# LayerNorm averages outside the attentions: the two channel halves added on GpSimd, then one product with the averaging matrix

**Profiler page.** How to read it: one execution, slowest core, us unless ns; L and a number is a source line. 1 busy time by engine, 2 the same in 40 slices (tenths; PEclk the granted TensorE clock), 3 DMA queues, 4 the chain that set the end, 5 groups by cost and what they waited for, 6 DMA issues and landing times. The chain is left out here.

```text
span 5280.9 us, 68238 instructions
## 1 busy us (share of the span) xinstructions
PE 4956.4 (94%) x23980; PEld 3048.0 (58%) x23980; DVE 3436.4 (65%) x5185; ACT 2365.3 (45%) x5308; POOL 2889.6 (55%) x1512
## 2 busy tenths in 40 slices
PE   8899999999999999999999789799996898989799
PEld 4466666666666666666666344577774555555455
DVE  3478788888878888888888455455544444454484
ACT  3255555555555555555555322144442333333332
POOL 0089889898999889898888611166660000000000
PEclk9899999999999999999999888899998999999899
DMA  6611111111111112111110355612201000000101
GB/s 227 215 42 43 32 34 48 43 31 41 39 46 43 26 39 47 42 33 41 39 46 16 77 144 177 161 43 54 71 16 63 24 24 11 19 18 12 56 4 54
DMA packets 229621, 295.69 MB, mean 56 GB/s; under 512 B 83194, under 2 KB 212798, under 8 KB 221766
## 3 DMA queue, kind: packets, MB, share of 16 engines
q1 hardware_dynamic: 227832, 289.45, 19.8%
q10 hardware_dynamic: 1488, 2.40, 0.2%
HBM read 177.91 MB, written 113.87 MB: 55 GB/s over the span
## 5 line engine op out<-in xcount | busy, mean ns | idle before, releaser
L694 POOL TENSOR_TENSOR diff_run_pool<-diff_run_pool,diff_probs 128x768 f32<-128x768 f32 x1053 | 2094.0, 1989 | 231.0 <-ACT diff_probs L522 107.6
L598 DVE TENSOR_REDUCE diff_maxes<-diff_max 128x1 f32<-128x512 f32 (+1 forms) x2880 | 1618.9, 627 | 462.2 <-PE diff_max L424 462.1
L522 ACT ACTIVATE diff_probs<-diff_ring 128x384 f32<-128x384 f32 x3456 | 1388.8, 506 | 842.4 <-PE diff_ring L413 813.9
L449 PE MATMUL diff_out_ps<-diff_probs,diff_vs 128*64 128x384 f32 x6912 | 1242.3, 495 | 0.0
L424 PE MATMUL diff_max<-diff_ks,diff_qs 96*128 96x512 f32 (+1 forms) x2880 | 1161.1, 405 | 33.1 <-DMA diff_ks<-qk_hi 20.5
L413 PE MATMUL diff_ring<-diff_qs,diff_ks 97*128 97x384 f32 x3456 | 984.7, 339 | 1.4 <-ACT diff_qs L529 0.4
L424 PEld LDWEIGHTS diff_max<-diff_ks,diff_qs 96*128 96x128 f32 x2880 | 546.0, 190 | 424.8 <-issue 311.9
L449 PEld LDWEIGHTS diff_out_ps<-diff_probs,diff_vs 128*64 128x64 f32 x6912 | 445.2, 136 | 504.3 <-issue 312.0
L413 PEld LDWEIGHTS diff_ring<-diff_qs,diff_ks 97*128 97x128 f32 x3456 | 653.5, 189 | 96.0 <-ACT diff_probs L522 4.5
L2095 POOL MEMSET ffn_before<- 128x128 f32 x1 | 0.2, 205 | 969.0 <-POOLq L1514 969.0
L1348 DVE TENSOR_REDUCE causal_maxes<-causal_max 128x2 f32<-128x768 f32 (+2 forms) x252 | 219.8, 873 | 260.6 <-PE causal_max L1220 175.0
(11 more groups left out here) (237 smaller groups left out, 5924.0 us busy)
## 6 DMA issues: line engine op xcount, KB each, us to landing
qk_hi<-proj_hi SPq DMA_DIRECT2D x12, 1536.0 KB, 5.8
qk_lo<-proj_lo SPq DMA_DIRECT2D x12, 1536.0 KB, 9.6
diff_qs<-qk_hi SPq DMA_DIRECT2D x64, 288.0 KB, 4.4
o_rows<-diff_normed SPq DMA_DIRECT2D x96, 192.0 KB, 1.9
diff_recip<-row_factors SPq DMA_DIRECT2D x190, 96.0 KB, 2.8
diff_ks<-qk_hi SPq DMA_DIRECT2D x62, 288.0 KB, 6.0
v_rows<-proj_vst SPq DMA_DIRECT2D x12, 768.0 KB, 7.6
diff_qs<-qk_lo SPq DMA_DIRECT2D x32, 288.0 KB, 5.3
```

Of the source, the lines that this page charges most:

```text
L449: mm = pe.matmul(out_ps[VD * j:VD * (j + 1), 0:w], vs[n % 2][:, g, j, :], probs[g % PBUF][:, j, 0:w], start=g == 0, stop=g == STEPS - 1, t ...
L522: act.activation(probs[g % PBUF][:, j, 0:w], ring[at % BANKS][:, 0:w], ACT.Exp, scale=SCALE).then_inc(s_taken, 1)
L598: dve.tensor_reduce(maxes[q % 2][:, j, s:s + 1, h], max_ps[u % MAX_BANKS][:, 0:w], AX.X, ALU.max).then_inc(s_red, 1)
L694: pool.tensor_tensor(to[:, :, 0:w], acc[:, :, 0:w], probs[g % PBUF][:, :, 0:w], ALU.add).then_inc(s_accp, 1)
```

**Starting point.**

- time, median of 3 runs: 5287.49 us (5284.23 to 5287.9)
- span of the profiled execution: 5280.9 us
- TensorE matmul busy: 4956.4 us, 94%
- VectorE busy: 3436.4 us, 65%
- ScalarE busy: 2365.3 us, 45%
- GpSimd busy: 2889.6 us, 55%
- recurrence stage, 4250 to 4400 us of the span: TensorE 133.79 us busy, VectorE 71.92, ScalarE 50.70, GpSimd 0.00; granted clock 0.98

**Reference program.**

```python
def reference(x, ...):                     # x: 2 x 256 channels x 48 x 48, T = 2304 tokens
    # layer 0: differential attention, 8 heads, then RMS norm per head and a projection
    x = x + _L0_conv_ref(_gn(x), ...)
    # layer 1
    t = _to_tokens(x)
    t = t + _L1_attn_ref(_ln_t(t), ...)
    t = t + _L1_ffn_ref(_ln_t(t), ...)
    return _from_tokens(t, x)

def _ln_t(v, eps=1e-5):
    m = jnp.mean(v, axis=-1, keepdims=True)
    s = jnp.var(v, axis=-1, keepdims=True)
    return (v - m) / jnp.sqrt(s + eps)

def _L1_attn_ref(x, ...):
    ...
    attn_out = attn_out @ o_w + o_b                              # causal attention, 4 heads
    parallel_repr = layer_norm(x + attn_out, ln1_g, ln1_b)
    seq = linear_recurrence(parallel_repr, ...)                  # elu features, cumulative K V
    seq_repr = layer_norm(parallel_repr + seq, ln2_g, ln2_b)
    combined = jnp.concatenate([parallel_repr, seq_repr], axis=-1)
    gate = jax.nn.sigmoid(combined @ cg_w + cg_b)
    merged = gate * parallel_repr + (1.0 - gate) * seq_repr
    ffn = jax.nn.gelu(merged @ ffn_w1 + ffn_b1, approximate=False) @ ffn_w2 + ffn_b2
    return layer_norm(merged + ffn, ln3_g, ln3_b)

def _L1_ffn_ref(x, ...):
    weights = (jnp.einsum('bsd,do->bso', x, wr) + br)[..., 0]
    # top half of the tokens by weight: gelu feed-forward times the weight, added to x; the others keep x
    ...
```

**Modification.** For each mean GpSimd adds the two channel halves of the input into a new tile of 128x384, and for each variance the two halves of the squares. TensorE then multiplies that one tile with the averaging matrix, where it multiplied two halves and accumulated. This is done in the middle stage, in the recurrence stage and in the last one; GpSimd follows the same `ORDER` as the other engines in the first two. In the last stage the square on ScalarE waits for the sum of the squares two chunks earlier instead of for the product. The core of the diff:

```diff
# middle stage
+        t_sum, sq_sum = ([sb(f"{n}{i}", [P, T]) for i in L] for n in ("t_sum", "sq_sum"))
...
                     elif name == "mean":
-                        pe.wait_ge(s_t[i], c + 1)
-                        for k in range(KC):
-                            mm = pe.matmul(bank[i][2][:, 0:T], mean_mat[:], t[i][:, k, :],
-                                           start=k == 0, stop=k == KC - 1)
-                        mm.then_inc(s_mean[i], 1)
+                        pe.wait_ge(s_tsum[i], c + 1)
+                        pe.matmul(bank[i][2][:, 0:T], mean_mat[:], t_sum[i][:], start=True, stop=True
+                                  ).then_inc(s_mean[i], 1)
                     elif name == "var":
-                        pe.wait_ge(s_dsq[i], c + 1)
-                        for k in range(KC):
-                            mm = pe.matmul(bank[i][3][:, 0:T], mean_mat[:], dev_sq[i][:, k, :],
-                                           start=k == 0, stop=k == KC - 1)
-                        mm.then_inc(s_var[i], 1)
+                        pe.wait_ge(s_sqsum[i], c + 1)
+                        pe.matmul(bank[i][3][:, 0:T], mean_mat[:], sq_sum[i][:], start=True, stop=True
+                                  ).then_inc(s_var[i], 1)
...
-                with pool.Fori(0, NC) as c:
-                    for i in L:
+                def stage(name, c, i):
+                    if name == "square":
                         add_halves(c, i)
+                    elif name == "mean":
+                        pool.wait_ge(s_t[i], c + 1)
+                        pool.tensor_tensor(t_sum[i][:], t[i][:, 0, :], t[i][:, 1, :], ALU.add).then_inc(s_tsum[i], 1)
+                    elif name == "var":
+                        pool.wait_ge(s_dsq[i], c + 1)
+                        pool.tensor_tensor(sq_sum[i][:], dev_sq[i][:, 0, :], dev_sq[i][:, 1, :], ALU.add
+                                           ).then_inc(s_sqsum[i], 1)
+
+                run_stages(pool, ORDER, stage)
...
# recurrence stage
                 def average(c, i, ready, count, src, to, done):
                     pe.wait_ge(ready[i], count)
-                    for k in range(KC):
-                        mm = pe.matmul(bank[i][to][:, 0:T], mean_mat[:], src[i][:, k, :],
-                                       start=k == 0, stop=k == KC - 1)
-                    mm.then_inc(done[i], 1)
+                    pe.matmul(bank[i][to][:, 0:T], mean_mat[:], src[i][:], start=True, stop=True
+                              ).then_inc(done[i], 1)
...
-                        average(c, i, s_res, ln(c, int(name[4])), res, 2, s_mean)
+                        average(c, i, s_ressum, ln(c, int(name[4])), res_sum, 2, s_mean)
                     elif name[:3] == "var":
-                        average(c, i, s_sq, ln(c, int(name[3])), sq, 3, s_var)
+                        average(c, i, s_sqsum, ln(c, int(name[3])), sq_sum, 3, s_var)
...
+                def stage(name, c, i):
+                    if name[:4] == "mean":
+                        pool.wait_ge(s_res[i], ln(c, int(name[4])))
+                        pool.tensor_tensor(res_sum[i][:], res[i][:, 0, :], res[i][:, 1, :], ALU.add
+                                           ).then_inc(s_ressum[i], 1)
+                    elif name[:3] == "var":
+                        pool.wait_ge(s_sq[i], ln(c, int(name[3])))
+                        pool.tensor_tensor(sq_sum[i][:], sq[i][:, 0, :], sq[i][:, 1, :], ALU.add
+                                           ).then_inc(s_sqsum[i], 1)
+
+                run_stages(pool, ORDER, stage)
...
# last stage: mean(n) and var(n) on TensorE change in the same way
...
-                        act.wait_ge(s_var, n - 1)
+                        act.wait_ge(s_sqsum, n - 1)
...
+                def sum_t(n):
+                    pool.wait_ge(s_ld[n % LANES], (n // LANES + 1) * 16)
+                    if n >= 2:
+                        pool.wait_ge(s_mean, n - 1)
+                    pool.tensor_tensor(t_sum[n % 2][:], t[n % LANES][:, 0, :], t[n % LANES][:, 1, :], ALU.add
+                                       ).then_inc(s_tsum, 1)
+
+                def sum_squares(n):
+                    pool.wait_ge(s_sq, n + 1)
+                    if n >= 2:
+                        pool.wait_ge(s_var, n - 1)
+                    pool.tensor_tensor(sq_sum[n % 2][:], sq[n % 2][:, 0, :], sq[n % 2][:, 1, :], ALU.add
+                                       ).then_inc(s_sqsum, 1)
+
+                sum_t(0)
+                for n in range(ITEMS):
+                    if n + 1 < ITEMS:
+                        sum_t(n + 1)
+                    sum_squares(n)
```

More of the change, by code:

```diff
@@ L772, in head_norm_and_layer1_inputs @@
              "hi_done", "lo_done", "v_mm", "v_done"))
+        s_tsum, s_sqsum = ([sem(f"{n}{i}") for i in L] for n in ("t_summed", "squares_summed"))
         with nc.Block() as block:
@@ L1475, in recurrence_gate_and_ffn @@
         std, rstd = per_lane("std", [P, T]), per_lane("rstd", [P, T])
+        res_sum, sq_sum = per_lane("res_sum", [P, T]), per_lane("sq_sum", [P, T])
         hid = per_lane("hid", [P, FF, T])
@@ L1497, in recurrence_gate_and_ffn @@
         s_tri, s_cgb = sem("tri_set"), sem("cgb_halved")
+        s_ressum, s_sqsum = ([sem(f"{n}{i}") for i in L] for n in ("res_summed", "squares_summed"))
         def ln(c, r):
@@ L1897, in routed_ffn @@
         std, rstd = ([sb(f"{n}{i}", [P, T]) for i in range(2)] for n in ("std", "rstd"))
+        t_sum, sq_sum = ([sb(f"{n}{i}", [P, T]) for i in range(2)] for n in ("t_sum", "sq_sum"))
         x = [sb(f"x{n}", [P, KC, T]) for n in range(ITEMS)]
@@ L1923, in routed_ffn @@
         s_scaled, s_done, s_out = sem("scaled"), sem("merged"), sem("stored")
+        s_tsum, s_sqsum = sem("t_summed"), sem("squares_summed")
         def columns(n):
@@ L1967, in mean @@
                 def mean(n):
-                    pe.wait_ge(s_ld[n % LANES], (n // LANES + 1) * 16)
+                    pe.wait_ge(s_tsum, n + 1)
                     if n >= 2:
                         pe.wait_ge(s_dev, n - 1)
[L1971 to L1974, removed]
+                    pe.matmul(mean_ps[n % 2][:, 0:T], mean_mat[:], t_sum[n % 2][:], start=True, stop=True
+                              ).then_inc(s_mean, 1)
                 def var(n):
-                    pe.wait_ge(s_sq, n + 1)
+                    pe.wait_ge(s_sqsum, n + 1)
                     if n >= 2:
                         pe.wait_ge(s_row, n - 1)
[L1980 to L1983, removed]
+                    pe.matmul(var_ps[n % 2][:, 0:T], mean_mat[:], sq_sum[n % 2][:], start=True, stop=True
+                              ).then_inc(s_var, 1)
                 def logit(n):
```

**Estimate beforehand.** It took the recurrence as mostly TensorE's matmul stream, busy 133.8 of 150 us. Recurrence 9 us off, middle +3, last -3 and some 10 us back for contention were summed as -3 us: 5284 us, range 5258 to 5318.

**After the run.** The edit cost 0.96% of the run time.

The changed kernel takes 5338.67 us (median, 5333.44 to 5342.89) against 5287.69 us before: a ratio of 1.0096, 95% interval 1.0082 to 1.011. It is 51 us slower, and outside the range of the forecast.

What follows compares the result with a forecast made beforehand.

Steps and rivals of the forecast that it cites:

- Each average gives back 0.65 us: All three stages: two of four matmuls leave each of 120 averages, 77 us of TensorE time at most.
- About half of the adds delay TensorE: Each recurrence pass: about five averages keep the 0.65 us, five have their chain lengthened, two are neutral.
- 0.3 to 0.35 us net at a place where TensorE already waits: Waits for squares or residual: an add of 0.95 us less 0.65 us of matmul lengthens the chain by 0.3 to 0.35.
- 9 us off in the recurrence: Recurrence: 6 passes, each with five averages gaining 0.65 us and five losing 0.35 us, make it 9 us shorter.
- GpSimd slows VectorE: VectorE beside GpSimd's adds: a quarter of a microsecond lost beside half of the adds, some 10 us given back.
- its rival for a slower kernel: LayerNorm chains: GpSimd slows VectorE by 0.3 us in most averages, adds near 1.3 us; about 5315 us; slower 0.32.
- The middle stage about +3 us, the last about -3 us: Middle: waits absorb means, variances lengthen, about +3 us. Last: only matmuls around early feed-forwards move, -3 us.
- The sum: Whole kernel: gains and losses together come to about nothing, -3 us, for a forecast of 5284 us.

Runs made afterwards that it cites:

- partial fill: Changed kernel with spare matmuls, results overwritten, ahead of only some of TensorE's waits, against the kernel before: 5313.65 us, ratio 1.0044.

**Why the prediction was wrong.**

The main cause: the kernel is 51 us slower because the GpSimd adds and the removed matmuls leave TensorE idle longer ahead of the averages, its granted clock falls to the lower level after those waits, and the matmuls behind them run at half rate. TensorE's idle time grew by 41 us; the matmuls that remain took 87 us longer; the removed ones gave back 77 us. With spare matmuls, whose results are overwritten, in nearly every wait of the recurrence stage its clock rose to 0.98, and the change cost 4.2 us there, against the kernel before with such matmuls, instead of 30.3.

- **Each average gives back 0.65 us.** The forecast took 77 us of TensorE time for 240 matmuls, each at full speed. The number removed is right, but that price held only as long as the clock did. With the second half of every average left out and no add, the kernel took 5253.9 us, 34 us less than before and not 77: the clock of the recurrence fell from 0.95 to 0.93 and that of the last stage's normalising part from 0.90 to 0.77. In that part 48 matmuls less made the stretch 8.8 us longer. Part of what a removed matmul gave was taken back by the slower ones beside it.
- **About half of the adds delay TensorE.** The forecast counted five lengthened places in each of six passes, 5 x 6 x 0.95 = 28.5 us of waiting in the recurrence, before the 0.65 us each that it set against them. With the adds in place and both halves still multiplied, TensorE's idle time there grew by 29.1 us, and 33 of the 72 averages waited for an add. This step was good in its sum. What the forecast left out is what such a wait does to the work behind it: the same kernel's matmuls, unchanged in number, took 27.1 us longer in that stage, and the kernel 74 us longer in all.
- **0.3 to 0.35 us net at a place where TensorE already waits.** This is the step that failed. The forecast took the add of 0.95 us less 0.65 us of matmul, and put what the wait does to the matmuls behind it at nothing. At the variance of the last LayerNorm in a pass the wait went from 1.99 to 3.82 us, as the add there took 1.76 us. Out of it TensorE ran at a clock of 0.52 for 6.4 us, and the next eight matmuls alone took 5.03 us instead of 2.74. The clock had stood in the profile that the forecast was made from (0.95 over the recurrence, 0.87 and 0.90 in the other two stages). The Trainium skill, "TensorE: Matmul & The Clock Gate", section What's actually happening, puts it so that TensorE's default state is the lower clock and activity releases it; the trace agrees, with 1.00 ahead of that wait, 0.52 behind it, and 1.00 again after 6.4 us of matmuls.
- **9 us off in the recurrence.** Even with spare matmuls in both kernels and the clock at 0.98 and 0.99, the stage was 4.2 us longer with the change, not shorter. As the spare matmuls also take up time that the change frees, this is no clean measure of the chain without the clock.
- **GpSimd slows VectorE.** The forecast set 10 us aside for this, since a VectorE add of 768 columns took 2196 ns beside GpSimd's adds in the attention stage, and its rival for a slower kernel, about 5315 us, rested on it. It did not happen in the LayerNorm chains: VectorE's operations took the same time as before (958 ns for the add of 768 columns, 548 ns for the deviations). It was GpSimd that paid, 1.64 to 1.76 us instead of 0.99 in 12 of the 72 adds of the recurrence, each of which began while a VectorE operation with two SBUF inputs was running. In the attention stage a VectorE add that began 0.33 us behind a GpSimd add took 2.31 us: there VectorE came second. So the 2196 ns were no measure of the LayerNorm chains.
- **The middle stage about +3 us, the last about -3 us.** They came out at +12.7 and +7.7 us, for the same reason: clocks of 0.81 and 0.77 instead of 0.87 and 0.90. The last stage's chain through VectorE and ScalarE was read rightly, the adds alone made it 0.7 us longer. But there TensorE is the engine that waits, and with less to do it ran at the lower clock more of the time, its feed-forward matmuls with it.
- **The sum.** The terms of the forecast, 9 us off in the recurrence, 3 us on in the middle stage, 3 us off in the last and 10 us on for contention, add up to 1 us slower and not to the 3 us faster that it went by. Beside 51 us that slip is small.

What stays open is the middle stage: with spare products in both kernels it is still 22.5 us longer with the change than without, 17.1 us of that as longer busy time for the same number of matmuls. A fill that holds the clock there was not tried, so how much of the 22.5 us the chain would keep is not known.

**What to carry to other kernels.**

Read the granted clock of each stage before you price a wait or a removed matmul: where TensorE stands between two waits, a longer wait or less work can cost more in slower matmuls than it moves on the chain. Where TensorE waited for the new link, taking work off it did not pay here, and even with no link added the 240 matmuls were worth 34 us and not 77. Where waits can't be removed, spare matmuls into a free bank can be worth trying: they took the kernel before from 5288.8 to 5236.7 us, while a partial fill of the changed kernel only moved the slow stretch to the next wait.

**What the runs showed of the hardware that was not expected.**

Fewer matmuls made a stretch longer (111.4 to 120.2 us with 48 less). A GpSimd add of 128x384 that began just behind a VectorE operation with two SBUF inputs took up to 1.76 us instead of 0.99, and the VectorE operation lost nothing; a VectorE add that began just behind a GpSimd add took 2.31 us instead of 0.96. And the length of one wait doesn't tell whether the clock falls: a wait of 1.99 us kept it at 1.00 in the kernel before, one of 1.97 us in the partly filled kernel was followed by 20 us at 0.53. In the 14 us ahead of the first, TensorE had waited once, for 0.43 us; ahead of the second twice, for 2.27 and 1.10 us.
